# First three weight sets loaded as float32 on the queue of x, and all evacuations of x shared by two engines

**Profiler page.** One profiled execution on the slowest core, in us unless ns is written; L12 is line 12 of the kernel. 1 busy time (PEld: TensorE's weight loads), 2 busy tenths in 40 slices (PEclk: granted clock), 3 DMA queues, 4 the chain that ended last, 5 costly groups with the idle time before them and its releaser, 6 DMA issues.

```text
span 1408.8 us, 19507 instructions; the slowest of 8 cores (1404.0 to 1408.8 us)
## 1 busy us (share of the span) xinstructions
PE 1350.3 (96%) x6666; PEld 624.6 (44%) x6666; DVE 802.9 (57%) x1387; ACT 344.5 (24%) x712; POOL 60.9 (4%) x73
## 2 busy tenths in 40 slices
PE   2799999999999999999999999999997999999997
PEld 1354444444444444444444444444443444444443
DVE  4656675475547546555754654665464555555555
ACT  4583221212112121211202222121122222222221
POOL 3331000000000000000000000000000000000000
PEclk9899999999999999999999999999999999999999
DMA  9943666319264282551841331143189254454432
GB/s 236 301 93 61 109 105 90 60 26 140 45 91 84 38 118 46 90 75 31 120 86 35 60 61 34 27 90 60 57 280 280 76 176 142 136 150 135 143 106 90
DMA packets 61088, 147.21 MB, mean 104 GB/s; under 512 B 31776, under 2 KB 46272, under 8 KB 48064
## 3 DMA queue, kind: packets, MB, share of 16 engines
q0 software_dynamic: 7248, 59.94, 28.1%
q1 hardware_dynamic: 53120, 79.70, 18.7%
q10 hardware_dynamic: 624, 6.33, 1.4%
HBM read 174.43 MB, written 36.70 MB: 150 GB/s over the span
## 4 chain that ended last, share of the span: by engine, by line
PE 90%; DMA 5%; ACT 3%; DVE 1%; issue 1%; POOL 0%; DVEq 0%; ACTq 0%; SPq 0%; POOLq 0%
PE ps L423 64%; PE ps L594 14%; PE ps L512 4%; PE ps L543 4%; DMA aop<-x 3%; PE ps L413 3%; ACT aop L617 2%; DMA aop<-sg 1%; DMA aop<-wob 1%; PE ps L539 0%; PE ps L400 0%; ACT L605 0%; ACT L643 0%; PE ps L499 0%; ACT sg L643 0%
## 5 line engine op out<-in xcount | busy, mean ns | idle before, releaser
L423 PE MATMUL ps<-aop,wset 128*128 128x512 bf16 x4200 | 906.7, 379 | 0.0
L423 PEld LDWEIGHTS ps<-aop,wset 128*128 128x128 bf16 x4200 | 410.9, 98 | 495.6
L594 PE MATMUL ps<-aop,wset 128*128 128x512 bf16 x896 | 203.8, 379 | 1.2 <-DMA aop<-wob 1.2
L594 PEld LDWEIGHTS ps<-aop,wset 128*128 128x128 bf16 x896 | 87.1, 98 | 103.5 <-issue 1.7
L681 ACT ACTIVATE cu<-ps 128x512 f32<-128x512 f32 x75 | 44.7, 596 | 354.8 <-PE ps L423 343.2
L643 ACT ACTIVATE sg<-ps 128x512 bf16<-128x512 f32 x128 | 74.3, 596 | 162.6 <-DVE ps L895 67.1
L889 DVE TENSOR_TENSOR cu<-ps,cu 128x512 f32<-128x512 f32 x75 | 51.8, 690 | 95.8 <-PE ps L423 89.9
L904 DVE TENSOR_TENSOR ps<-ps,cu 128x512 f32<-128x512 f32 x75 | 52.1, 695 | 77.5 <-PE ps L423 77.5
L895 DVE TENSOR_TENSOR ps<-ps,cu 128x512 f32<-128x512 f32 x75 | 52.4, 699 | 72.6 <-PE ps L423 72.0
L892 DVE TENSOR_TENSOR cu<-ps,cu 128x512 f32<-128x512 f32 x75 | 51.8, 691 | 69.3 <-PE ps L423 68.5
L413 PE MATMUL ps<-aop,wset 128*128 128x512 bf16 x320 | 79.1, 408 | 10.0 <-ACT aop L617 10.0
(11 more groups left out here) (107 smaller groups left out, 766.8 us busy)
## 6 DMA issues: line engine op xcount, KB each, us to landing
wset<-wp POOLq DMA_DIRECT2D x45, 1024.0 KB, 10.1
aop<-x SPq DMA_DIRECT2D x16, 1024.0 KB, 17.5
wob<-wo POOLq DMA_DIRECT2D x4, 2048.0 KB, 29.1
wset<-x SPq DMA_DIRECT2D x8, 1024.0 KB, 6.2
fh<-x SPq DMA_DIRECT2D x8, 1024.0 KB, 6.3
gs<-og SPq DMA_DIRECT2D x28, 256.0 KB, 7.4
wset<-gs SPq DMA_DIRECT2D x8, 896.0 KB, 7.2
aop<-wob ACTq DMA_DIRECT2D x3, 2048.0 KB, 17.2
```

The costliest lines, as they stand in the source:

```text
L423: ins = e.matmul(out, w_op(m, wop)[:, kk * 128:(kk + 1) * 128], a_op(i, op)[:, kk * H:(kk + 1) * H], start=(kk == 0 and name in ("P1", "P6 ...
L594: ins = e.matmul(ps[n][:], tokens, wo_sb[n][:, k * 512:(k + 1) * 512], start=False, stop=(k == KD - 1), skip_group_check=True)
```

**Starting point.**

- measured time, median (range): 1409.35 us (1409.1 to 1409.57)
- profiled execution: 1410.31 us
- its span, slowest core: 1408.8 us
- spans of the cores: 1404.0 to 1408.8 us
- TensorE busy: 1350.3 us, 96%
- VectorE busy: 802.9 us, 57%
- ScalarE busy: 344.5 us, 24%
- GpSimd busy: 60.9 us, 4%

**Task.**

```python
x = x + attn(layernorm(x))        # attn:
    xn = rmsnorm(x, rms_w)
    ga, gb = xn @ Wga.T, xn @ Wgb.T
    out_gate = silu(ga) * gb
    f = sigmoid(xn @ Wf.T + bf)
    z = (xn @ Wz.T) * sigmoid(xn @ Wzg.T)
    h = linear_scan(f, z)         # along the tokens
    y = (out_gate * h) @ Wout.T + bout + x
x = x + ffn(layernorm(x))         # top 2 of 32 low-rank experts
```

**Change tried.** The first three weight sets no longer come through GpSimd's casting queue. SyncE's queue loads each as two halves of 1 MiB in float32, behind chunks 3, 4 and 7 of x, each half into a place of its own (operands of token half 1 that are not yet filled, and the buffers `cu` and `fh`). GpSimd casts them, a quarter at a time, behind the normalization of the same chunk. Step 0, 1, ... of a first-half projection waits for the quarters that it uses. VectorE evacuates one bank of every chunk, ScalarE the other. Both engines' order around the first chunks changes: chunk 3 is evacuated ahead of the scale and the statistics of chunk 4, and chunk 7 ahead of those of chunk 8.

```diff
+QUARTERS = (B11, B21, T4, B22)
+WEIGHTS_BEHIND = (3, 4, 7)
-def dve_blocks(c):
-    return 8 * (c % 2)
...
+    wstage = [a_op(1, op).bitcast(F32) for op in (A11, A12, S3, A22)] + [cu[:, 0:2048], fh[:].bitcast(F32)]
...
 (GpSimd)
+        def cast_w(m, q):
+            half = QUARTERS[q] // 2
+            e.wait_ge(st_ld[2 * m + half].sem, st_ld[2 * m + half].at(m, half))
+            e.tensor_copy(w_op(m, QUARTERS[q]), wstage[2 * m + half][:, (QUARTERS[q] % 2) * 1024:(QUARTERS[q] % 2 + 1) * 1024]
+                          ).then_inc(pool_w.sem, pool_w.mark(m, q))
-        e.wait_ge(x_ld[1].sem, x_ld[1].at(1))
-        load_w(0)
         for c in range(NC):
             xn_of(c)
-            if c in (1, 3):
-                load_w(c // 2 + 1)
+            if c in WEIGHTS_BEHIND:
+                for q in range(4):
+                    cast_w(WEIGHTS_BEHIND.index(c), q)
             if c in (11, 13):
                 load_w(c // 2 - 2)
 (SyncE)
         for c in range(NC):
             load_x(c)
+            if c in WEIGHTS_BEHIND:
+                m = WEIGHTS_BEHIND.index(c)
+                for half in range(2):
+                    e.dma_start(out=wstage[2 * m + half], in_=wp_h[m * 128:(m + 1) * 128, half * 2048:(half + 1) * 2048]
+                                ).then_inc(st_ld[2 * m + half].sem, st_ld[2 * m + half].mark(m, half))
 (TensorE)
     def wait_evac(e, c):
-        if dve_blocks(c):
-            e.wait_ge(dve_ev.sem, dve_ev.at(c))
+        e.wait_ge(dve_ev.sem, dve_ev.at(c))
         e.wait_ge(act_ev.sem, act_ev.at(c, KD - 1))
...
-            if b == 0 and sc == 0:
+            if b == 0 and p < 3:
+                e.wait_ge(pool_w.sem, pool_w.at(p, 2 * sc + 1))
+            elif b == 0 and sc == 0:
                 e.wait_ge(w_ld[p % 3].sem, w_ld[p % 3].at(p))
 (ScalarE)
-            for k in range(dve_blocks(c), KD):
+            for k in range(8, KD):
...
-        for c in range(5):
-            scale_of(c)
-            if c == 1:
-                e.wait_ge(rms_ld.sem, rms_ld.at("all"))
-            if c >= 1:
-                evac_of(c - 1)
+        scale_of(0)
+        scale_of(1)
+        e.wait_ge(rms_ld.sem, rms_ld.at("all"))
+        evac_of(0)
+        scale_of(2)
+        evac_of(1)
+        scale_of(3)
+        evac_of(2)
+        evac_of(3)
+        scale_of(4)
         for h in range(NS):
-            if 5 + h < NC:
+            if 5 + h < NC and h != 3:
                 scale_of(5 + h)
             if 4 + h < NC:
                 evac_of(4 + h)
+            if h == 3:
+                scale_of(8)
 (VectorE)
         def evac_of(c):
-            if not dve_blocks(c):
-                return
...
-        for c in range(5):
-            stats_of(c)
-            if c == 2:
-                e.wait_ge(rms_ld.sem, rms_ld.at("all"))
-            if c >= 2:
-                evac_of(c - 1)
+        stats_of(0)
+        stats_of(1)
+        stats_of(2)
+        e.wait_ge(rms_ld.sem, rms_ld.at("all"))
+        evac_of(0)
+        stats_of(3)
+        evac_of(1)
+        evac_of(2)
+        evac_of(3)
+        stats_of(4)
         for h in range(NS):
+            if h == 3:
+                evac_of(7)
             if 5 + h < NC:
                 stats_of(5 + h)
...
-            if 4 + h < NC:
+            if 4 + h < NC and h != 3:
                 evac_of(4 + h)
```

More of the change, by code:

```diff
@@ L219, in emit_program @@
     x_ld = [signal(f"x_ld{b}", 16) for b in range(6)]
+    st_ld = [signal(f"st_ld{b}", 16) for b in range(6)]
     w_ld = [signal(f"w_ld{s}", 16) for s in range(3)]
@@ L239, in emit_program @@
     pool_xn = signal("pool_xn")
+    pool_w = signal("pool_w")
     act_aw = signal("act_aw")
```

**Outcome.** Run time stayed within half a per cent, down by 0.42%.

The changed kernel takes 1403.84 us (median of 5, 1402.63 to 1404.59) against 1409.43 us (median of 5): a ratio of 0.9958, interval 0.9944 to 0.9973, so 5.6 us less where 10 were forecast; the time lies just inside the upper end of the stated range of 1393 to 1404. The profiled execution took 1402.63 us, its span is 1400.6 us (cores 1397.1 to 1400.6).

The account below looks back on a forecast made before the run. The prediction took TensorE's waits in the opening, up to 139.15 us, as what the change could shorten. 6 us ahead of step 4 plus 4 behind it made 10 us off 1409.43: 1399 us, between 1393 and 1404.

Parts of the forecast that it names:

- a gain ahead of the groups reaches the end nearly whole: Behind the opening, from 139.15 us, grouped products follow each other without gaps, so time gained in front reaches the end nearly whole.
- step 4 some 6 us earlier: Opening: with x and weights in line, chunk 7 lands near 46 us and step 4 starts near 59, from 65.45.
- step 0 some 5 us earlier: Start of TensorE's direct steps: chunk 3's evacuation no longer waits for chunk 4, so step 0 (36.66 us) starts 5 us earlier.
- 4 us recovered behind step 4: From step 4 to the groups, 73.7 us: of about 10 us of waits and slowly clocked steps, 4 are recovered.
- the sum 6 + 4: Whole gain in the opening: 6 us ahead of step 4 plus 4 us behind it, 10 us.
- VectorE sets some of the pace: Behind step 4: VectorE, with the added evacuations, sets some of the pace; 4 of the 10 us counted recovered.
- the 64 that TensorE alone needs: From step 4 to the groups: eight pairs of transposition and step plus eight steps alone take 64 us without waits.
- The other side: Opening loads: single queue moves only 205 GB/s, step 4 slips some 8 us, kernel about 1413 us; slower given 0.04.

**Why the prediction was right on the direction and nearly twice too large.**

**What made the kernel faster: the place of the first three weight sets in the line of x.** The change saves 5.6 us (ratio 0.9958). The same kernel with only the loads put back to the casting queue took 1409.56 us, a ratio of 0.9994: nothing is left. The kernel before with the new loads alone took 1405.59 us, 4.3 us less than the 1409.93 beside it. Before, all three sets ran on a queue of their own while chunks 4, 5 and 6 of x were being loaded, and those chunks came 8 to 9 us apart (VectorE's statistics at 30.15, 39.30 and 47.37 us on the slowest core). In line, two sets stand ahead of chunk 5, which comes no earlier on that count (39.33 on the slowest core), but the third stands behind chunk 7: the statistics of chunk 6 follow those of chunk 5 by 4.3 us (43.60) and start 5.2 us earlier on the mean of the cores (42.8 against 48.0).

That the casting loads were slow in themselves is not the reason. The DMA queues from 20 to 45 us on the slowest core, before (q0 casts the weights, q1 loads x) and after (q1 loads both): packets, MB, share of the 16 DMA engines:

```profile
q0 software_dynamic: 366, 2.74, 66.2%
q1 hardware_dynamic: 370, 2.72, 34.0%
...
q1 hardware_dynamic: 1140, 8.30, 99.9%
```

The MB of q0 are those written in bfloat16, and twice as many were read: 5.48, with the 2.72 of x 8.2 MB, against 8.3 after. About as much was read in the same time, but x got a third of it. The third set is 2 MiB of reading that no longer competes with chunk 6, some 6 us at 331 GB/s by estimate. The Trainium skill, "DMA: Bandwidth & Descriptors", section "Queues, rings and completion order", says that each DMA engine takes turns, packet by packet, between the queues that it has work for; the 366 and 370 packets agree.

**Right: a gain ahead of the groups reaches the end nearly whole.** On the mean of the cores the groups (the long part behind the 20 direct steps) start 6.4 us earlier (131.5 against 137.9), and the kernel takes 5.6 us less.

**Right: step 4 some 6 us earlier.** The prediction put the gain ahead of step 4 (the first step that needs chunks 4 to 7) at 6 us by counting chunk 7 as the twelfth MiB in line at 3.2 us each, there near 46 us. VectorE began on chunk 7 at 48.47 us on the slowest core, without a wait. On the mean of the cores step 4 starts at 60.0 us instead of 66.2. The size is in part luck: the forecast gave all of it to the loads, but with the new loads alone step 4 starts at 61.3, 4.9 us earlier, and the rest came with the order and the sharing.

**Right but worth little by itself: step 0 some 5 us earlier.** It starts 5.3 us earlier on the mean (32.1 against 37.4). With only the loads put back it is 5.0 earlier (32.4), and TensorE then waits 4.22 us for chunk 5 and 1.39 for chunk 6 (slowest core), so that step 4 starts at 65.3. With only the order of ScalarE and VectorE put back, step 0 loses 3.1 us and the groups only 0.9. Here an early start in front of a load that was not early was given back at the next waits.

**Wrong: 4 us recovered behind step 4.** This is the term of the sum 6 + 4 that failed. From step 4 to the groups it takes 71.5 us on the mean, against 71.8 before: 0.3 recovered instead of 4. The prediction saw 10 us of waits and slow steps there and counted 4 of them as recovered; the only thing that it named to shorten them was ScalarE's evacuation of the even chunks, halved from 4.3 to 2.1 us. With the even chunks evacuated by ScalarE alone, and the rest of the change kept, that stretch takes 71.7 us. In the profile of before, the evacuations stand as the releasers of the waits ahead of transpositions 11 and 15, 2.3 us each, but they were not what TensorE waited for. The wait ahead of transposition 11 in the kernel before, in TensorE's timeline, then GpSimd's normalization of chunk 11, then ScalarE ahead of it:

```profile
87.08 1.05 PE L400 MATMUL ps<-idbf,zb 128*128 128x128 bf16 x16 [2.26 <-ACT aop L617]
```

```profile
84.67 2.05 POOL L279 TENSOR_SCALAR zb<-aop,lnp 128x2048 bf16<-128x2048 f32 x1 [4.61 <-ACT lnp L609]
```

```profile
77.69 2.16 ACT L617 ACTIVATE aop<-ps,rmsfb_s 128x128 bf16<-128x128 bf16 x8
79.86 1.28 ACT L643 ACT_TABLE_LOAD   x1
81.16 1.08 ACT L643 ACTIVATE sg<-ps 128x512 bf16<-128x512 f32 x2
82.26 1.28 ACT L605 ACT_TABLE_LOAD   x1
83.56 0.20 ACT L605 ACTIVATE lnp<-lnp 128x2 f32<-128x2 f32 x1
```

Transposition 11 (the one of chunk 11) needs the evacuation of chunk 9, the 2.16 us that end at 79.85, 7 us before it starts. What comes last is GpSimd's normalization, ending at 86.72, which stood for the scale of chunk 11, which stood behind two loads of ScalarE's function table and two gates: 79.86 to 83.54. The statistics that this scale needs had been ready at 81.47. The evacuation that runs when the wait ends is chunk 10's, and transposition 11 does not need it. After the change the same chain ends in the same wait. ScalarE, then GpSimd:

```profile
72.85 2.15 ACT L634 ACTIVATE aop<-ps,rmsfb_s 128x128 bf16<-128x128 bf16 x8
75.02 1.28 ACT L660 ACT_TABLE_LOAD   x1
76.32 1.08 ACT L660 ACTIVATE sg<-ps 128x512 bf16<-128x512 f32 x2
77.42 1.28 ACT L622 ACT_TABLE_LOAD   x1
78.71 0.20 ACT L622 ACTIVATE lnp<-lnp 128x2 f32<-128x2 f32 x1
```

```profile
79.83 2.05 POOL L286 TENSOR_SCALAR zb<-aop,lnp 128x2048 bf16<-128x2048 f32 x1 [4.61 <-ACT lnp L626]
```

GpSimd ends at 81.88, and transposition 11 starts at 82.25 after 2.15 us of idling. That this block is what is left was shown by taking its table loads away: with the gates on `ga` and `zg` computed by a function of the scale's own table (other values, the same work) the stretch takes 66.9 us instead of 71.5, step 4 starts 1.8 us earlier still, and the kernel takes 1397.32 us. The Trainium skill, "ScalarE: Activation LUTs", section "Table sets: the hidden batching unit", advises to batch calls by table set, and says that one set holds both the logarithm and the exponential; the traces agree, with no load between the scale's two functions and one of 1.28 us on each side of the gates.

**Right in small part: VectorE sets some of the pace.** The prediction gave this as the reason to recover 4 and not 10. With the table loads gone and VectorE's work unchanged, the stretch falls to 66.9 us against the 64 that TensorE alone needs by the forecast's count, so at most 2.9 us can be VectorE's there. Some of them are. On seven cores step 4 runs slowly after its wait (4.54 to 5.30 us instead of 3.62); on core 3 it took 3.61, yet the stretch is 66.9 there too, because transposition 8 then waited 1.92 us for chunk 8, whose statistics VectorE takes behind the evacuation of chunk 7 in the new order (56.45 us, behind 55.31).

**The other side did not come.** That the one queue would move only 205 GB/s, as in the stretch with both queues, failed: it moved 331 GB/s from 20 to 25 us. The 205 counted the weights as written in bfloat16, half of what was read of them; as read, the stretch with both queues moved as much (8.2 MB in 25 us, above).

**What the trace of before already held.** Three blocks of table load, gates and table load stand in ScalarE's order in the kernel before, ahead of the scales of chunks 7, 11 and 15, and the change touches none of them.

**What to carry to other kernels.**

When two streams feed one pipeline, put what is needed later behind what is needed first in one line, and judge it by when the last operand ahead of the next barrier lands: here the new loads alone, with the statistics of chunk 6 starting 6.6 us earlier, were worth 4.3 us, and a first step 5 us earlier nothing without them. Before pricing a wait by its named releaser, check that the waiting instruction needs that very piece of work; where an in-order engine is named, look at what it did ahead of the last thing that is really needed. A function of another table set in an engine's small per-chunk chain cost two loads here, 1.28 us each; putting the gates behind the next scale only moved the loads into the next chunk's chain, and taking the loads away was worth 6.6 us.

**What the runs showed of the hardware that was not expected.**

A table load took 1.28 us and the next activation followed at once (75.02 to 76.30, then 76.32). The Trainium skill, "ScalarE: Activation LUTs", section "What ACT_TABLE_LOAD costs", gives 1283 ns for the load, which agrees, and a drain of 1380 ns beside it for every switch; in these rows the load starts 0.02 us behind the evacuation that ends at 75.00, so no such drain shows.

Step 4, at the end of a wait of 2.90 us, ran at a granted clock of 0.50 in the changed kernel (60 to 65 us) and took 5.54 us instead of 3.62. On the eight cores it took 4.76 to 6.17. The wait alone does not settle it: without the table loads, after waits of 2.52 and 2.55 us, the step took 5.30 on the slowest core and 3.61 on core 3.

A load that casts on its way read as many bytes beside x as the plain loads did in line (8.2 and 8.3 MB in 25 us); what it cost was the share that x lost.
